# The last softmax of a graph network: the order of maxima and sums over chunks of columns

### What does this kernel compute?

```python
h = jnp.maximum(_layernorm(x, axis=-1), 0.0)
# _L3_gnn_ref(h, edge_index, beta, W1, b1, W2, b2); the kernel gets src, dst sorted by dst
edge_msg = jax.nn.relu(x[src]) + EPS
logits = beta * edge_msg
m = jax.ops.segment_max(logits, dst, num_segments=num_nodes)
e = jnp.exp(logits - m[dst])
s = jax.ops.segment_sum(e, dst, num_segments=num_nodes)
alpha = e / s[dst]
h = jax.ops.segment_sum(edge_msg * alpha, dst, num_segments=n)
h = jax.nn.relu(h @ W1 + b1) @ W2 + b2
return h            # x = x + h
```

### What was edited?

Before, `ahead` of a chunk ran before `sums` of the chunk in front of it, for all chunks. Now chunks 0 and 1 go through `ahead`, `sums` and the queueing of their quads one after the other; then `ahead` runs for chunks 2 and 3, and from there `sums` of a chunk is followed by `ahead` of the chunk two further on. On ScalarE the exponentials of a chunk are moved between the quads of the chunk whose sums of rows VectorE makes at that time: before the copy of the quad with the given number (`q3`, `q6`).

```diff
--- before.py
+++ after.py
@@ -546,10 +546,12 @@
             list(range(QUADS_C * n, QUADS_C * (n + 1))) for n in range(1, NC)] + [list(range(RUN // 4))]
         STREAM_AT = [sum(map(len, STREAM[:n])) for n in range(NC + 2)]
 
-        def two_steps(n, first, second):
+        def two_steps(n, first, second, between={}):
 
             for j in range(len(STREAM[n]) + 1):
                 at = STREAM_AT[n] + j
+                if j in between:
+                    between[j]()
                 if j < len(STREAM[n]):
                     first(at, STREAM[n][j])
                 if j:
@@ -915,20 +917,23 @@
 
                 copy_turn = copy_turned(1, 1)
 
-                def rows_of(n):
-                    two_steps(n, lambda at, q: copy_turn(at, at % 2), lambda at, q: hidden(at, at % 2))
+                def late_exps():
+                    act.wait_ge(exp_ready, NC + 1)
+                    for part in late[1:3]:
+                        act.activation(part, part, ACT.Exp).then_inc(exp_done, 1)
+
+                def rows_of(n, **between):
+                    two_steps(n, lambda at, q: copy_turn(at, at % 2), lambda at, q: hidden(at, at % 2),
+                              {int(j[1:]): does for j, does in between.items()})
 
                 exps(0)
-                exps(1)
-                rows_of(0)
-                for n in range(1, NC):
-                    if n + 1 < NC:
-                        exps(n + 1)
-                    else:
-                        act.wait_ge(exp_ready, NC + 1)
-                        for part in late[1:3]:
-                            act.activation(part, part, ACT.Exp).then_inc(exp_done, 1)
-                    rows_of(n)
+                rows_of(0, q3=lambda: exps(1))
+                rows_of(1, q3=lambda: exps(2), q6=lambda: exps(3))
+                for n in range(2, NC - 2):
+                    rows_of(n, q3=lambda: exps(n + 2))
+                rows_of(NC - 2)
+                late_exps()
+                rows_of(NC - 1)
                 rows_of(NC)
                 normed[0] = NC
 
@@ -2074,18 +2079,20 @@
 
                 for words in decay_from:
                     link(v.memset(words[:, 0, :], 0.0))
-                ahead(0)
-                sums(0)
-                ahead(1)
-                for c in range(1, NC):
-                    if c + 1 < NC:
-                        ahead(c + 1)
-                    if c == 1:
-                        add_rows(0)
+                for c in range(2):
+                    ahead(c)
+                    sums(c)
+                    add_all()
+                    add_rows(c)
+                ahead(2)
+                ahead(3)
+                for c in range(2, NC):
                     sums(c)
                     add_all()
                     if c < NC - 1:
                         add_rows(c)
+                    if c + 2 < NC:
+                        ahead(c + 2)
                 first_columns()
                 v.sem_inc(carries_read, 1)
                 cols = slice(0, RUN)
```

### What did one profiled run look like?

One profiled execution on the slowest core, in us unless ns is written; L12 is line 12 of the kernel. 1 busy time (PEld: TensorE's weight loads), 2 busy tenths in 40 slices (PEclk: granted clock), 3 DMA queues, 4 the chain that ended last, 5 costly groups with the idle time before them and its releaser, 6 DMA issues.

```text
span 1656.8 us, 12192 instructions
## 1 busy us (share of the span) xinstructions
PE 595.6 (36%) x2523; PEld 318.2 (19%) x2523; DVE 1126.5 (68%) x3242; ACT 180.7 (11%) x374; POOL 1215.7 (73%) x1193
## 2 busy tenths in 40 slices
PE   0106774126666453373500225500000004655550
PEld 0002221012222243121300113200000003434440
DVE  7779998349999999898838874761312069788600
ACT  0000000000000131000102322500000002222210
POOL 5777776777777777777767577787777744777775
PEclk9999887555555555555555567755555555555555
DMA  1314772511111111120122022020000031000000
GB/s 39 88 44 162 249 249 69 185 20 20 19 20 19 14 14 14 21 85 1 13 87 88 10 91 90 9 102 12 24 13 14 12 106 29 23 23 23 11 13 9
DMA packets 53800, 88.38 MB, mean 53 GB/s; under 512 B 25216, under 2 KB 44712, under 8 KB 49753
## 3 DMA queue, kind: packets, MB, share of 16 engines
q0 software_dynamic: 37712, 19.20, 7.8%
q1 hardware_dynamic: 9550, 42.33, 6.7%
q10 hardware_dynamic: 6458, 26.03, 4.3%
HBM read 43.22 MB, written 45.23 MB: 53 GB/s over the span
## 4 chain that ended last, share of the span: by engine, by line
POOL 45%; DVE 28%; issue 18%; PE 4%; DMA 2%; POOLq 1%; ACT 1%; DVEq 0%; SPq 0%
POOL buf_ab L973 12%; POOL x_src L973 9%; POOL rows L973 7%; POOL out_x L979 6%; POOL h_table L979 5%; DVE x_ring L1624 5%; DVE wide_c L1629 5%; POOL key_b L973 3%; DVE buf_ab L1690 2%; POOL level_table L979 2%; DVE buf_ab L1683 2%; DVE x_src L2009 2%; PE ps_o L2482 1%; PE ps_o L2480 1%; POOL key_i L973 1%
## 5 line engine op out<-in xcount | busy, mean ns | idle before, releaser
L979 POOL DMA_INDIRECT out_x<-rows,tail_index x196 | 199.5, 1018 | 98.3 <-issue 59.0
L973 POOL DMA_INDIRECT buf_ab<-in_x,dst_raw x196 | 199.4, 1018 | 69.6 <-issue 69.6
L973 POOL DMA_INDIRECT rows<-edge_rows,row_index x196 | 200.1, 1021 | 64.7 <-issue 59.4
L973 POOL DMA_INDIRECT x_src<-in_x,src_index x196 | 202.3, 1032 | 59.7 <-issue 59.7
L2412 PE MATMUL ps_u<-bond_rows,w_t 32*128 32x512 f32 x392 | 150.5, 1132 | 107.4 <-DVE x_ring L1624 98.9
L1624 DVE TENSOR_TENSOR x_ring<-ps_u,rows 128x1024 f32<-128x1024 f32 x98 | 115.3, 1218 | 5.7 <-PE ps_u L2412 2.0
L973 POOL DMA_INDIRECT x_src<-x_table,key_i x90 | 94.1, 1046 | 33.0 <-issue 27.1
L979 POOL DMA_INDIRECT h_table<-x_src,hot x90 | 89.6, 995 | 36.4 <-issue 27.1
L1629 DVE TENSOR_REDUCE wide_c<-x_ring 128x64 f32<-128x1024 f32 x98 | 114.3, 1207 | 0.0
L2503 PE MATMUL ps_o<-hot 128*128 128x391 f16 x392 | 100.4, 387 | 33.3 <-DVE hot L1339 31.6
L1337 DVE TENSOR_SCALAR hot<-lo_iota,src_lo 128x782 f16<-128x782 f16 x196 | 87.5, 446 | 3.3 <-PE ps_t L2498 1.4
(11 more groups left out here) (482 smaller groups left out, 1712.4 us busy)
## 6 DMA issues: line engine op xcount, KB each, us to landing
x_ring<-in_x ACTq DMA_DIRECT2D x6, 1136.0 KB, 5.6
out_x<-x_ring ACTq DMA_DIRECT2D x6, 1136.0 KB, 4.6
y_table<-x_ring SPq DMA_DIRECT2D x8, 784.0 KB, 8.6
buf_ab<-h_table SPq DMA_DIRECT2D x4, 1568.0 KB, 8.4
buf_ab<-in_x ACTq DMA_DIRECT2D x5, 1136.0 KB, 5.4
out_x<-buf_ab ACTq DMA_DIRECT2D x5, 1136.0 KB, 4.2
edge_rows<-buf_ab SPq DMA_DIRECT2D x7, 700.0 KB, 3.4
buf_ab<-in_x,dst_raw POOLq DMA_INDIRECT x196, 3.4
```

The lines of the kernel that those rows point to most:

```text
L973: gp.indirect_dma_start(out=to, out_offset=None, in_=table, in_offset=bass.IndirectOffsetOnAxis(ap=rows_at, axis=0), bounds_check=table.sh ...
L979: gp.indirect_dma_start(out=table, in_=of, in_offset=None, out_offset=bass.IndirectOffsetOnAxis(ap=rows_at, axis=0), bounds_check=table.sh ...
```

### How long did it take before?

| | |
|---|---|
| median of 3 runs | 1667.33 us |
| the three runs | 1667.33, 1667.34, 1658.71 us |
| profiled execution, its time | 1658.55 us |
| profiled execution, its span | 1656.8 us |
| busy over the span: GpSimd (POOL) | 1215.7 us, 73% |
| VectorE (DVE) | 1126.5 us, 68% |
| TensorE (PE) | 595.6 us, 36% |
| ScalarE (ACT) | 180.7 us, 11% |
| mean granted TensorE clock | 0.594 of full speed |

### Did it help?

New time over old: 1.0047, so close to no change.

The kernel takes 1667.85 us (median of 20 runs) where it took 1665.51 us (median of 20); run against run the ratio is 1.0047, 95% interval 1.003 to 1.0064, that is 7.8 us more. Both profiled executions belong to the lower group: 1664.6 us of span after, 1656.8 us before.

A forecast was written before the change was run, and what follows sets the result against it. The prediction took GpSimd's row stores in the last softmax to bound the kernel. A later start of chunk 2 brought 1667.3 + 6.8 = 1674.1 us; it predicted 1674 us, 1663 to 1681 in 8 of 10 cases.

The forecast's parts named there:

- the idle GpSimd before chunk 2: Last softmax: GpSimd is done with chunk 1 near 1434 us, then idles some 10 us before chunk 2.
- the new wait on ScalarE: Each preparation's third quad sum waits about 4.6 us, as ScalarE runs both exponentials before the ReLU that quad needs.
- What bounds the layer: Last softmax: GpSimd's row stores bind, 37.3 us for a chunk of 28 columns; VectorE needs 32.9 and stays ahead.
- The first sum of chunk 2's quads: On VectorE, put near 1444.5 us, 12 us later than before, behind two preparations after chunk 1's sums.
- Chunk 2's first store: GpSimd was to start chunk 2 about 6.5 us later than before the change.
- neither won back nor much enlarged: The loss at chunk 2 stays about the same, as VectorE's chunk grows to 37.4 us, as long as GpSimd's.
- The sum: Whole kernel: 1667.3 us before plus 6.8 us of loss gives 1674.1 us.
- The other side: If ScalarE's exponentials hold up no quad, chunk 2 comes near 1435 us, GpSimd starves less, time about 1665 us.

### Why was the prediction right?

The main cause of the measured outcome: the change put the exponentials of a chunk ahead of a ReLU on ScalarE whose quad VectorE needs before it can go on. In each of the three preparations (`ahead`) before chunk 2's sums, VectorE waits for this, 4.31 + 4.47 + 4.47 us, and so GpSimd, which sets the end of the kernel with its row stores, runs dry for 10.04 us. From VectorE's first operation in the last layer to the last store, the change cost 8.8 us. With the exponentials queued behind that ReLU among the quads of chunks 0 and 1 alone, and all else as changed, the layer ended 9.8 us earlier, so more than the whole cost was gone.

The prediction held in its mechanism: it named the idle GpSimd before chunk 2, the new wait on ScalarE, and what would happen without it.

- What bounds the layer, GpSimd's stores and not VectorE, was read rightly. GpSimd needs some 37 us for a chunk and VectorE needed 32.9. Chunk 0's stores started 18 us earlier and this bought nothing: GpSimd then stood idle 15.78 us for chunk 1.
- The first sum of chunk 2's quads was put at 1444.5 us and came at 1442.23. From the start of the layer this is 107.6 us foretold and 106.4 measured. GpSimd's idle time was put at some 10 us and was 10.04. Chunk 2's first store was to come 6.5 us later and came 5.2 later, or 6.3 from the start of the layer.
- The new wait was put at 4.6 us and was 4.3 to 4.5, the chunk at 37.4 us and was 37.5. That the loss would be "neither won back nor much enlarged" by it was a little too kind: 6.3 us at chunk 2 became 8.8 at the last store. GpSimd stood idle for 1.01 us each before chunks 3 and 4, where its usual gap is 0.30, since VectorE's chunk was now just longer than its own. Of the 2.5 us that came on top, such gaps make 1.8, and the rest is stores that took longer (158.4 us in all from chunk 2 on against 157.6), for which no cause is shown. With the exponentials behind the ReLU in chunks 2 to 4 alone, 1.8 us came back.
- The sum, 6.8 us more, stands against 7.8 us by the ratio of 1.0047 and 8.8 us in the layer; what it left out is the 2.5 us in the later chunks. That the forecast time of 1674.1 us is further off is a matter of its starting point and not of the loss: runs of one kernel fall into two groups some 9 us apart, the three known then had their median, 1667.33 us, in the upper group, and the median of the 20 after, 1667.85, is in the lower one. With medians that jump so, it is in part luck which time inside 1663 to 1681 us was measured. It is luck too that the ratio lies just inside the 0.5% to which the prediction gave its largest chance, 0.51: its interval reaches from 0.3 to 0.64%.
- The other side that was named was that no quad is held up by exponentials, chunk 2 comes near 1435 us, and the time is some 2 us under the kernel before. The kernel with the exponentials behind the ReLU everywhere shows just this within the layer: chunk 2's first store 98.1 us from the layer's start, which is 1435.0 on the clock of the kernel before, and the layer 2.7 us shorter. Over the whole time its ratio of 0.9984 (0.9956 to 1.0013) can't be told from 1. The expectation written before that run, 7 us less, was wrong. It took all three waits, 13.25 us together, as gain, but 3.6 us of them came back, as a wait of 1.44 us for the exponentials and as waits for the pace of the quads, 3.5 us for each.
- VectorE's order alone, with two preparations between the sums of chunks 1 and 2, isn't what costs: that same kernel keeps it. Nor do the waits alone cost their length: with VectorE's old order and only the exponentials of chunks 3 to 6 put ahead of the ReLU, four waits of 4.5 us lengthened the layer by 2.8 us, since GpSimd still had finished columns to store meanwhile. The loss is what both make together: the new order puts three of the waits ahead of chunk 2, where GpSimd runs out of columns to store.

The Trainium skill ("Trainium Architecture — The Big Picture", Inside one NeuronCore) says that each engine has an instruction stream of its own and meets the others only at semaphores. The trace agrees: ScalarE stood idle 5.51 us at the exponentials' semaphore, while the ReLU behind them ran only once they were through.

### What carries over to other kernels?

When work for a later stage is put between two steps of a stream that another engine is waiting for, ask two things: how long is the work, and how long will it wait for its own input at that place. Here the exponentials take 1.8 us, but they were queued 5.5 us before their input came, and moving them behind one ReLU took that wait from 4.5 us to nothing, though 3.6 of the 13.25 us in three such waits came back elsewhere. And count an early start only up to the next gap: stores that begin 18 us earlier are worth nothing if the queue that ends the kernel runs dry afterwards.

### What did the runs show of the hardware?

Two of the six profiled executions hold one slow gather of GpSimd in a part of the kernel that the change does not touch. Timeline of GpSimd, in the kernel with the exponentials behind the ReLU in all chunks:

```profile
768.89 1.08 POOL L978 DMA_INDIRECT key_b<-node_last,hot  x1 [0.31 <-issue]
770.28 11.24 POOL L978 DMA_INDIRECT key_b<-node_last,hot  x1 [0.30 <-issue]
781.82 1.00 POOL L978 DMA_INDIRECT key_b<-node_last,hot  x1 [0.31 <-issue]
```

One gather takes 11.24 us where its neighbours take 1.0 to 1.1; in the kernel with the exponentials behind the ReLU in chunks 2 to 4 alone one takes 12.61 us at nearly the same place (769.78 us), and in the other four none there is over 1.5 us. The last layer of these two executions begins 9.2 and 11.2 us later than that of the changed kernel, and this is about the distance, 8 to 11 us, between the two groups into which the runs of every kernel here fall. Why it happens, and whether it makes every run of the upper group, is left open: only profiled executions have traces. What they show fits: these two are the only ones of the six that belong to an upper group.

Otherwise an indirect store of 128 rows holds GpSimd 1.02 us on average with 0.30 us between two. The Trainium skill ("DMA: Bandwidth & Descriptors", Latency and other measured facts) gives about 1 us to the first byte for DMAs that GpSimd issues and puts it down to the overhead of GpSimd's emission. The 1.02 us is of that size, but it is the time for which GpSimd is held; no run here shows the time to the first byte.
